# Another order inside the attention steps, and all four masked retention banks made by VectorE

## The diff under test

Within one step it changes the following, and nothing outside the steps.

- The mask product of the fourth bank, `decayed(3)`, is made by VectorE from PSUM. ScalarE's copy into `ret_raw` and GpSimd's product are gone.
- VectorE takes the maxima of banks 2 and 3 before the subtraction of bank 1, takes the statistics of the retention output after that, and makes the reciprocal and the division of the cross-attention output (`den_r`, `tail[:, 1]`) after the values and gates instead of before `ret_n`.
- ScalarE makes all four masked query groups before `oT_ret`, fills `row_buf` after `oT_ret`, takes `ret_ln` and `ret_rstd` back to back, and takes the second exponential after `tailT`.
- TensorE transposes score bank 0 before `back(T0, oT_x, ...)`, and score bank 1 after the retention scores and the tail's transposes instead of before the query projection. The counting matmuls of the router follow the value projections.

```diff
 # TensorE
-                    wait(pe, ret_masked, 3 * (b2 + 1))
-                    wait(pe, ret_last_ready, b2 + 1)
+                    wait(pe, ret_masked, 4 * (b2 + 1))
...
+                if on(b4):
+                    score_trans(b4, 0)
                 if on(b5):
                     wait(pe, oT_x_ready, b5 + 1)
                     back(T0, oT_x, x_back)
-                if on(b4):
-                    score_trans(b4, 0)
...
-                if on(b4):
-                    score_trans(b4, 1)
...
                 if on(b4):
+                    score_trans(b4, 1)
                     score_trans(b4, 2)
...
-                    wait(pe, ret_masked, 3 * upto(b1))
-                    wait(pe, ret_raw_ready, upto(b1))
+                    wait(pe, ret_masked, 4 * upto(b1))
 # ScalarE
+                if on(b1):
+                    wait(act, proj_qk, b1 + 1)
+                    wait(act, ret_scores, 4 * b1)
+                    act.activation(kT[:], MB[:, S:2 * S], ACT.Copy).then_inc(qk_ready, 1)
+                    for g in range(G):
+                        act.activation(qg[:, g, :], MB[:, 0:S], ACT.Copy, scale=mask_cols[:, g:g + 1]).then_inc(qk_ready, 1)
+                if on(b2):
+                    wait(act, ret_pv, b2 + 1)
+                    act.activation(oT_ret[:], MA[:], ACT.Copy).then_inc(oT_ret_ready, 1)
                 if on(b6):
...
                     act.activation(rows_b6[:, r, :, 0:D], res[:, 1:2, :].to_broadcast([S, 2, D]), ACT.Identity,
...
-                if on(b1):
-                    wait(act, ret_scores, 4 * (b1 + 1))
-                    wait(act, ret_last_ready, b1)
-                    act.activation(ret_raw[:], SC[J - 1][:], ACT.Copy).then_inc(ret_raw_ready, 1)
-                if on(b4):
                     exps(3)
 # VectorE
                     softmax_sub(0)
+                    softmax_max(2)
+                    softmax_max(3)
                     softmax_sub(1)
-                    softmax_max(2)
                 if on(b2):
                     wait(dve, ret_back, b2 + 1)
                     v.bn_stats(ret_stats[:], heads(MA[:], 0, DH)).then_inc(ret_stats_ready, 1)
...
+                if on(b1):
+                    decayed(3)
 # GpSimd
-                if on(b1):
-                    if b1 == 0:
-                        pool.wait_ge(ld_decay[J - 1], 16)
-                    wait(pool, ret_raw_ready, b1 + 1)
-                    wait(pool, ret_pv, b1)
-                    g.tensor_tensor(p_ret[:, J - 1, :], ret_raw[:], decay_sb[:, J - 1, :], ALU.mult).then_inc(ret_last_ready, 1)
```

More of the change, by code:

```diff
@@ L135, in decoder_layer @@
         res_shift = sb("res_shift", [S, 2])
-        ret_raw = sb("ret_raw", [S, G * S])
         x1T = sb("x1T", [D, S])
@@ L275, in decoder_layer @@
         x1_ready = sem("x1_ready")
-        ret_raw_ready = sem("ret_raw_ready")
         tailT_ready = sem("tailT_ready")
@@ L304, in decoder_layer @@
         ret_tail_ready = sem("ret_tail_ready")
-        ret_last_ready = sem("ret_last_ready")
         x2_kept = sem("x2_kept")
@@ L594, in step @@
                         wait(pe, qk_ready, 5 * upto(b1))
-                    if batch(i - 2) is not None and batch(i - 2) < NB - 1:
-                        rank(batch(i - 2))
                     if on(b0):
@@ L600, in step @@
                         last = mm(MB[:, GL:GL + D], xT[b0 % 2][:], W["Wg"], start=True, stop=True)
+                    if batch(i - 2) is not None and batch(i - 2) < NB - 1:
+                        rank(batch(i - 2))
                     if on(b3):
@@ L751, in exps @@
                     act.activation(p_exp[:, u, :], ST[u][:], ACT.Exp, scale=SCALE).then_inc(x_exp, 1)
-                def query_groups(groups):
-                    for g in groups:
-                        act.activation(qg[:, g, :], MB[:, 0:S], ACT.Copy, scale=mask_cols[:, g:g + 1]).then_inc(qk_ready, 1)
                 def key_groups(groups):
@@ L775, in step @@
                                    scale=res_rstd[:, 1:2], bias=res_shift[:, 1:2]).then_inc(row_ready, 1)
-                if on(b1):
[L778 to L784, removed]
-                if on(b1):
-                    query_groups(range(2, G))
                 if on(b5):
@@ L795, in step @@
                         act.activation(x2T[:], MB[:, S:2 * S], ACT.Copy).then_inc(x2T_ready, 1)
-                if on(b1):
-                    wait(act, gl_ready, gl_steps(b1))
-                    act.activation(gate_e[:], gl[:, (b1 - 6) % 8, 0:D], ACT.Exp, scale=-1.0).then_inc(gate_e_ready, 1)
                 if on(b2):
@@ L801, in step @@
                     act.activation(ret_ln[:], ret_mv[:, 1:2], ACT.Ln, bias=eps_ret).then_inc(ret_ln_ready, 1)
-                if on(b4):
-                    exps(0)
                 if on(b2):
@@ L808, in step @@
                 if on(b1):
+                    wait(act, gl_ready, gl_steps(b1))
+                    act.activation(gate_e[:], gl[:, (b1 - 6) % 8, 0:D], ACT.Exp, scale=-1.0).then_inc(gate_e_ready, 1)
+                if on(b4):
+                    exps(0)
+                if on(b1):
                     wait(act, gate_e_ready, b1 + 1)
                     act.activation(gate_l[:], gate_e[:], ACT.Ln, bias=one).then_inc(gate_l_ready, 1)
-                if on(b1):
                     wait(act, gate_l_ready, b1 + 1)
@@ L814, in step @@
                     act.activation(gate_r[b1 % 2][:], gate_l[:], ACT.Exp, scale=-1.0).then_inc(gate_r_ready, 1)
-                if on(b4):
-                    exps(1)
+                if batch(i - 2) is not None and batch(i - 2) < NB - 1:
+                    gate_pair(batch(i - 2))
                 if batch(i - 1) is not None and batch(i - 1) < NB - 1:
                     gate_exp(batch(i - 1))
-                if batch(i - 2) is not None and batch(i - 2) < NB - 1:
-                    gate_pair(batch(i - 2))
                 if on(b3):
@@ L830, in step @@
                 if on(b4):
+                    exps(1)
+                if on(b4):
                     exps(2)
-                if on(b1):
-                    wait(act, ret_scores, 4 * (b1 + 1))
-                    wait(act, ret_last_ready, b1)
-                    act.activation(ret_raw[:], SC[J - 1][:], ACT.Copy).then_inc(ret_raw_ready, 1)
-                if on(b4):
                     exps(3)
@@ L1047, in step @@
                     v.bn_stats(ret_stats[:], heads(MA[:], 0, DH)).then_inc(ret_stats_ready, 1)
-                if on(b4):
-                    softmax_max(3)
+                if n2 is not None:
+                    one_hot(n2)
                 if on(b2):
@@ L1052, in step @@
                     v.bn_aggr(ret_mv[:], ret_stats[:]).then_inc(ret_mv_ready, 1)
-                if on(b5):
-                    wait(dve, x_back, b5 + 1)
-                    v.reciprocal(den_r[:].unsqueeze(2), heads(T0[:], DH, DH + 1)).then_inc(den_ready, 1)
                 if on(b4):
                     softmax_sub(2)
[L1058 to L1062, removed]
+                if n2 is not None:
+                    one_hot_sum(n2)
                 if on(b2):
@@ L1088, in step @@
                                     ALU.add).then_inc(gl_ready, 1)
+                if n2 is not None:
+                    gate_sums(n2)
+                    hot_positions(n2)
+                if on(b5):
+                    wait(dve, x_back, b5 + 1)
+                    v.reciprocal(den_r[:].unsqueeze(2), heads(T0[:], DH, DH + 1)).then_inc(den_ready, 1)
                 if n1 is not None:
@@ L1092, in step @@
                 if n2 is not None:
-                    gate_sums(n2)
-                    hot_positions(n2)
+                    destinations(n2)
+                if on(b5):
+                    wait(dve, den_ready, b5 + 1)
+                    wait(dve, tail_trans, tails(i - 1))
+                    v.tensor_tensor(tail[:, 1, :].rearrange("p (h d) -> p h d", d=DH), heads(T0[:], 0, DH),
+                                    den_r[:].unsqueeze(2).to_broadcast([S, H, DH]), ALU.mult).then_inc(x_tail_ready, 1)
+                if n1 is not None:
+                    language_weights(n1)
                 if on(b1):
                     decayed(0)
[L1098 to L1102, removed]
                     decayed(1)
-                if n1 is not None:
-                    router_logits(n1)
                 if n2 is not None:
@@ L1108, in step @@
                     destination_rows(n2)
+                if n1 is not None:
+                    router_logits(n1)
                 if on(b1):
                     decayed(2)
+                if batch(i) is not None and batch(i) < NB - 1:
+                    language_max(batch(i))
+                if n2 is not None:
+                    second_gates(n2)
                 if n1 is not None:
                     top_values(n1)
[L1113 to L1118, removed]
+                if on(b1):
+                    decayed(3)
                 for k, b, ready in halves:
@@ L1127, in step @@
```

(4 more changed lines are left out.)

## The computation

```python
Q, K, V = split_heads(x @ Wq), split_heads(x @ Wk), split_heads(x @ Wv)
G = swish(x @ Wg + bg)
scores = einsum('bhtd,bhsd->bhts', Q, K) / sqrt(dh)
ret = einsum('bhts,bhsd->bhtd', scores * Dmask, V)      # Dmask: decay per head, causal
ret = (ret - mean) / sqrt(var + 1e-3) * gamma + beta     # over the 128 columns
x1 = layernorm(x + (ret * G) @ Wo + bo)
...
q, k, v = x1 @ q_w.T + q_b, ctx @ k_w.T + k_b, ctx @ v_w.T + v_b
attn = softmax(q k^T / sqrt(dh));  x2 = layernorm(x1 + (attn v) @ o_w.T + o_b)
...
# top 2 of 8 experts per token (router with language weights), gelu FFN 128-512-128,
# gated sum, residual, layer norm
```

## Where the time went without the edit

| What | Value |
|---|---|
| Median of 3 runs | 615.83 us (615.41 to 617.68) |
| Profiled execution | 613.02 us, span in the trace 611.2 us |
| Mean granted TensorE clock | 0.943 |
| Busy share of the span, TensorE, VectorE, ScalarE, GpSimd | 81%, 74%, 70%, 54% |

### Its profile

One profiled execution on the slowest core, in us unless ns is written; L12 is line 12 of the kernel. 1 busy time (PEld: TensorE's weight loads), 2 busy tenths in 40 slices (PEclk: granted clock), 3 DMA queues, 4 the chain that ended last, 5 costly groups with the idle time before them and its releaser, 6 DMA issues. The chain is left out here.

```text
span 611.2 us, 18069 instructions
## 1 busy us (share of the span) xinstructions
PE 497.6 (81%) x5343; PEld 396.8 (65%) x5344; DVE 452.0 (74%) x1475; ACT 428.5 (70%) x1288; POOL 329.7 (54%) x508
## 2 busy tenths in 40 slices
PE   3779999889889989989988988566789999999600
PEld 2456766666666656666656665444689999999500
DVE  2478888988998998998898898873535666665266
ACT  2478888888888788888878886664726666656426
POOL 1444344345545645554555555323757777787760
PEclk9699999999999999999999999995879999999955
DMA  6470000000100100010001000002222222222082
GB/s 222 148 289 20 10 11 19 11 11 19 38 19 18 32 25 18 19 32 24 20 19 37 19 18 17 17 24 53 81 61 65 68 70 68 66 59 77 26 309 103
DMA packets 30953, 34.58 MB, mean 57 GB/s; under 512 B 5608, under 2 KB 24300, under 8 KB 30496
## 3 DMA queue, kind: packets, MB, share of 16 engines
q1 hardware_dynamic: 26496, 25.07, 13.5%
q0 software_dynamic: 4384, 8.60, 4.2%
HBM read 22.49 MB, written 11.61 MB: 56 GB/s over the span
## 5 line engine op out<-in xcount | busy, mean ns | idle before, releaser
L875 ACT ACTIVATE hT<-bank,w_cur 128x128 f32<-128x128 f32 x284 | 80.8, 373 | 60.7 <-PE bank L668 60.6
L751 ACT ACTIVATE y_all<-bank 128x512 f32<-128x512 f32 x128 | 77.4, 605 | 22.2 <-PE bank L529 19.5
L1011 DVE TENSOR_REDUCE mx<-bank 128x4 f32<-128x512 f32 x128 | 86.5, 679 | 4.0 <-PE bank L519 3.9
L1404 POOL DMA_INDIRECT y_by_token<-y_sb,y_ids x71 | 76.6, 1079 | 19.8 <-issue 15.7
L668 PE MATMUL bank<-xtT,w_cur 128*128 128x128 f32 x568 | 80.4, 288 | 4.8 <-DVE xtT L1222 4.3
L1017 DVE TENSOR_TENSOR y_all<-bank,mx 128x512 f32<-128x512 f32 x128 | 82.8, 668 | 0.0
L529 PE MATMUL bank<-ident_sb,y_all 128*128 128x128 f32 x512 | 77.9, 275 | 4.4 <-ACT y_all L751 3.6
L677 PE MATMUL bank<-w_sb,hT 128*128 x568 | 77.1, 281 | 0.7 <-ACT hT L875 0.7
L1007 DVE TENSOR_TENSOR y_all<-bank,y_all 128x512 f32<-128x512 f32 x96 | 62.4, 685 | 20.4 <-PE bank L519 20.4
L668 PEld LDWEIGHTS bank<-xtT,w_cur 128*128 128x128 f32 x568 | 73.9, 203 | 5.3 <-DVE xtT L1222 4.5
L1366 POOL TENSOR_TENSOR ret_m<-ret_n,gate_mul 128x128 f32<-128x128 f32 x32 | 14.6, 456 | 113.7 <-DVE ret_n L1066 113.7
(11 more groups left out here) (155 smaller groups left out, 1073.6 us busy)
## 6 DMA issues: line engine op xcount, KB each, us to landing
xt<-rows_by_expert SPq DMA_DIRECT2D x71, 65.0 KB
y_all<-y_by_token SPq DMA_DIRECT2D x16, 256.0 KB, 5.6
w1b_sb<-in_w1b SPq DMA_DIRECT2D x1, 2576.0 KB, 10.2
xT<-in_x_T SPq DMA_DIRECT2D x32, 64.0 KB, 2.4
ctxT<-in_ctx_T SPq DMA_DIRECT2D x32, 64.0 KB, 2.9
w_sb<-in_w SPq DMA_DIRECT2D x1, 2048.0 KB, 8.1
out<-y_all SPq DMA_DIRECT2D x8, 256.0 KB, 2.0
x_all<-in_x SPq DMA_DIRECT2D x1, 1536.0 KB, 6.5
```

Of the source, the lines that this page charges most:

```text
L751: act.activation(p_exp[:, u, :], ST[u][:], ACT.Exp, scale=SCALE).then_inc(x_exp, 1)
L875: act.activation(hT[r % HSLOT][:, c, :], UP[r % USLOT][:, c * TILE:(c + 1) * TILE], ACT.Gelu, bias=w1_cur[r][:, F + c:F + c + 1]).then_inc ...
L1011: v.tensor_reduce(mx[:, G * j:G * j + G], SC[j][:].rearrange("p (g s) -> p g s", g=G), AX.X, ALU.max).then_inc(x_max, 1)
L1404: g.indirect_dma_start(y_rows, bass.IndirectOffsetOnAxis(ap=y_ids[r][:, 0:1], axis=0), y_sb[r][:], None, bounds_check=NOWHERE - 1, oob_is_ ...
```

## Timing with the edit

New time over old: 0.976, so faster.

The changed kernel took 601.98 us (median of 4 runs, 601.04 to 602.66) where the kernel before took 616.44 us (median of 4): a ratio of 0.976, 95% interval 0.974 to 0.979. The time forecast was 611 us, so the direction was right and the gain was nearly three times the one forecast. The profiled execution took 601.76 us.

A forecast was written before the change was run, and what follows sets the result against it. VectorE was taken to set the pace, TensorE close behind. Saving 0.75 to 0.85 us a step against 0.685 added gave about 3 us over some 30 full steps, plus 1 to 2 us in first and last steps: 611 us, range 601 to 620.

The forecast's parts named there:

- What bounds the kernel: Full attention steps: VectorE sets the pace, busy 152.8 of 170 us, with TensorE close behind at 151.0.
- The waits: VectorE in full steps: reordering removes 0.75 to 0.85 us of waits a step, leaving 0.3 to 0.4.
- the wait for the transposed retention output: VectorE, ahead of the statistics: one maximum more there covers this wait, 0.38 us a step.
- that for the deviation: VectorE's wait for the retention output's standard deviation: back-to-back logarithm and exponential shorten it, 0.26 us a step.
- that for the scores: VectorE's wait for the retention scores: moved reciprocal and division fill most of it, 0.46 us a step; scores start earlier.
- The price of the product: VectorE, fourth mask product: adds 0.685 us a step; the GpSimd product removed is not on the path.
- net gain of 0.1 us a step: Full steps: 0.75 to 0.85 us saved against 0.685 added, about 3 us over some 30 steps.
- The strongest way to a slower kernel: ScalarE's later oT_ret copy and row_buf delay TensorE; VectorE recovers half of 1.1 us: 0.13 us a step lost, 620 us.
- The first and last steps: Steps where VectorE is not full: their chain shortens, gaining about another 1 to 2 us.
- the shorter chain: First and last steps: a copy and a GpSimd product leave the chain, about 1 to 2 us.

## Looking back

### Why the direction was right and the size wrong

The main cause of the measured gain is the new order of VectorE's own operations, in step with the new orders of TensorE and ScalarE. VectorE sets the pace of the attention steps (busy 152.8 of 170 us before, 164.2 after), and in its old order it stood still for operands that in the new one are ready when their turn comes. With the new order everywhere but the fourth mask product left to ScalarE and GpSimd, the kernel took 596.9 us, 20.6 less than the kernel before (617.6 beside it). With VectorE's list put back in its old order, and all else as changed, it took 622.1 us instead of 602.0; TensorE's and ScalarE's new orders, without VectorE's, were worth 7 us (628.9 to 622.1). VectorE's new list with the old lists of the other two was not run, so how much it would bring alone is open.

**What bounds the kernel: right.** The prediction named VectorE as the engine that sets the pace. The product taken over in the old order made the kernel 11.3 us slower (628.9 against 617.6 us), although it took 0.64 us a step from ScalarE and 1.28 us from GpSimd.

**The waits: right in place, and near in size.** It expected 0.75 to 0.85 us of VectorE's waits a step to go, out of 1.1, and 0.3 to 0.4 to be left. The new order alone, with the product left on GpSimd, took VectorE's idle time in a period of four steps from 5.05 to 2.21 us, 0.71 a step; with the product as well it was 1.60, so 0.86 a step less than before, and 0.40 left. Between 150 and 320 us the wait for the transposed retention output went from 5.4 us to nothing, that for the deviation from 3.7 to 0.1, that for the scores from 6.6 to 3.0. With the maxima, subtractions and statistics put back in their old order the kernel took 613.4 us and waited 0.56 us a step ahead of the statistics. With the reciprocal and the division put back it took 623.3 us, waited 0.58 us a step for the reciprocal's operand, and the wait for the scores was 6.1 us.

**The price of the product: the step that failed.** The prediction charged VectorE 0.685 us a step for the fourth product, the duration in its row, and put GpSimd's product, which goes in exchange, at nothing, as not on the path. (The row that it read this from shows GpSimd's product alone, and not what stood beside it on VectorE.) So it was left with a net gain of 0.1 us a step. Over a period of four steps the product on VectorE made a step 0.29 us longer in the old order (47.83 to 48.99 us for four) and 0.16 us longer in the new one (44.54 to 45.18). In whole kernels that was 11.3 and 5.1 us, where 0.685 over 30 steps would be some 20 us. Three things make the difference:

- The operation behind a product starts 0.60 us after it, not 0.68. Four products cost 2.40 us, not 2.74.
- GpSimd's product had been holding up small router operations of VectorE, of 4 to 16 elements per partition, and its going gives that time back. In the kernel before, three of them, the second gates, `l_sub` and `diff`, took 1.20, 0.40 and 0.30 us, each ending with the product; with the product on VectorE, in the old order, they took 0.16, 0.14 and 0.15. In the new order with the product on GpSimd the second gates were clear of it (0.16), but `l_sub` and `diff` took 0.78 and 0.51 us, and 0.14 and 0.13 when it went.
- In the new order the product also fills some of the waits that remain: VectorE's idle time in a period fell from 2.21 to 1.60 us.

From the kernel before to the changed one, VectorE's busy time in a period rose by 0.80 us only, 0.20 a step. The operations' durations account for it: the three named above give 1.47 us back; of the router's other operations `hot_sum` (0.35 to 0.18), `l_pair` (0.44 to 0.34) and `g_sum` (0.35 to 0.28) give 0.34 and `l_w` (0.16 to 0.35) takes 0.19; 2.40 less 1.62 is 0.78. As operations overlap by up to 0.08 us, the close match is in part luck. These last four kept their old durations when only the product went, so their change goes with the new order; that they too end with GpSimd operations beside them is read from the traces and was not tested.

The largest item was shown by itself: in the kernel before, moving the second gates ahead of the third product, and nothing else, gave 610.5 us against 617.6. The row stood in the groups of the kernel before (150 to 320 us), a mean of 1,209 ns for an operation on 128x4 elements, and the prediction passed it by:

```profile
L987 DVE TENSOR_TENSOR row_buf<-g_exp,row_buf 128x4 f32<-128x4 f32 x4 | 4.8, 1209 | 0.0
```

The Trainium skill, in "SBUF — State Buffer", section "SBUF: two separate sides", has the rule: VectorE and GpSimd share one pair of ports under an exclusive lock; of a VectorE operation with two SBUF inputs and a GpSimd operation that reads SBUF, the one that starts first holds it for the whole instruction, and the other waits. By that rule the second gates, which read two SBUF tiles and come just behind GpSimd's product, wait for it to end, and the trace agrees: 1.20 us beside it, 0.16 without. The residual sums, with one operand in PSUM, took 0.47 us for two beside the same product, which agrees too.

**The strongest way to a slower kernel: it did not come.** It was that the copy `oT_ret`, behind four query groups in ScalarE's list, and ScalarE's later `row_buf` hold TensorE up. They did not hold it up more than before: TensorE waited 9.2 us for `oT_ret` in 170 us, where it had waited 11.1, and VectorE no longer waited for what comes of it, having a sixth operation to do in that time.

**The first and last steps: the gain did not come.** It expected 1 to 2 us more there from the shorter chain. By the traces, the 29 full steps take 326.85 us instead of 344.99, so 18.1 us are gained, while the medians are only 14.5 apart and the profiled executions 11.2. The third sequence's `ret_n` starts at 43.38 us instead of 41.57; from the last `ret_n` to the last residual sum it takes 35.61 us instead of 32.49, and the rest 194.2 instead of 192.2. The windows from the last `ret_n` on, before and then after:

```profile
386.50:419.00 32.50, 20.83 (x211) 15.10 (x212) 20.97 (x90) 18.26 (x47) 10.08 (x14) 0.93 0.11 32
```

```profile
370.20:405.80 35.60, 22.96 (x211) 16.82 (x212) 21.09 (x92) 18.69 (x47) 10.11 (x14) 0.85 0.11 31
```

After the same work, the granted clock of TensorE was 0.85 instead of 0.93 there. That the new order is the reason is not shown: in the kernel before with only the second gates moved, the third `ret_n` started at 44.28 us and the stretch behind the last one took 35.07 us, at a granted clock of 0.73, and the profiled execution of the kernel before (613.0 us) was quicker than each of its other runs. What the change does to the first and last steps stays open.

**What the change could have left out.** The product moved to VectorE is a loss of 5 us within the new order (602.0 against 596.9 us with it left on ScalarE and GpSimd); the two were measured beside separate runs of the kernel before (616.4 and 617.6 us), and by the ratios to these it is 6.5. It costs less than the 11 us of the old order partly because it fills waits that remain, partly because in the new order GpSimd's product held up `l_sub` and `diff` for longer. Whether these two could be moved clear of it as well was not tried.

### What to carry to other kernels

Where one engine is near its limit, count its waits and its work separately: reorder its list so that each operand is ready when its turn comes, and test every piece of work that is moved onto it by itself, as a change that is faster as a whole may hold a part that is slower. In such an engine's groups look for rows whose duration does not fit their size (1.2 us for 128x4 elements here); moving that one operation was worth 7 us, half of what the whole change brought. When work leaves another engine, ask what that work had been holding up, even if the other engine is not on the path. Price a repeated operation by the distance from start to start, not by its duration.

### What the runs showed of the hardware that was not expected

- A VectorE operation with two SBUF operands took 1.20 us beside a GpSimd product of 1.27 us and 0.16 us away from it; two others took 0.90 and 0.58 us when they started 0.42 and 0.74 us behind such a product's start, and 0.14 and 0.13 away from it, whereas residual sums with one operand in PSUM, beside the same product, kept their 0.47 us for two.
- Operations of 128x512 elements on VectorE, from PSUM, started 0.60 us apart though each lasted 0.68 us.
